# Other interleavings of the same steps: new order strings for all engines in both phases of a two-layer network

### Which function is being tuned?

```python
x = x + L0_attn(layernorm(x))            # short convolutions, gated delta rule, 4 heads, output gate
x = x + L0_xattn(layernorm(x), ctx_512)  # causally masked attention, then attention to ctx, 16 heads of 32, each with a gelu MLP
x = x + L0_ffn(layernorm(x))             # attention across sequences, 16 heads of 8, then top 2 of 8 experts
x = x + L1_attn(layernorm(x))            # causal attention, 16 heads of 8
x = x + L1_xattn(layernorm(x), ctx_512, itok)   # 8 expert MLPs, weighted by ctx_512 over the ids in itok
x = x + L1_ffn(layernorm(x))             # top 2 of 8 experts
```

### What was edited?

Only the strings in ORDER differ. Each generator still emits the same steps in the same sequence; what changes is how the steps of different generators follow each other in a queue. Compared place by place, other characters stand at these numbers of places:

| string | before | after | places that differ |
|---|---|---|---|
| one, pe | 1249 | 1253 | 553 |
| one, act | 992 | 996 | 243 |
| one, dve | 1248 | 1252 | 572 |
| one, pool | 528 | 532 | 273 |
| last, pe | 2224 | 2228 | 1203 |
| last, act | 1016 | 1021 | 512 |
| last, dve | 1153 | 1160 | 576 |
| last, pool | 668 | 678 | 382 |
| last, sp | 398 | 411 | 304 |

The strings are longer by one character for each generator; that character finds a generator at its end and emits nothing. The first line of some strings, from the diff:

```diff
 ORDER = {
     "one": {
         "pe":
-            "333000011122230113200110312200022031031101203220102100123013202101010201021213021013212132231132230003203003230321113310313001000103101122210011300311"
+            "330003112203121021300013112220000130213101232020102100123012302101010201021210321013212312312130223002303003121303213313010010002103101113022001130311"
...
         "act":
-            "000111222033301023001010103122112012202231331330322001102001230100210132112112323000023200321113031011003103100313222111012220201333023311312232300200"
+            "000212211330310023000110103122112012202231331330322001102001230100210312112113220300202300321113030111003101300322311211012220201333023311312203230200"
...
         "dve":
-            "000111022233312300110000112210001221022331000133301222330111210332220123012102010020001330320131023011110130212310310121003222020002112112101001030130"
+            "010301123202310321000002121001120231213012300031013222330111212302201323012102010002130033020311023011101302121310311021023022200002121111210010103030"
...
         "pool":
-            "001122330010100223100020011111220031122211220000220333030011133133111133222222223333303331000001111123222223303331000011001111000200011322330022001223"
+            "100123230002110002311001200012211210231120102202100230030333311311231113232222223333333030110000111123222322303330001110001111000020211220033233001102"
...
     "last": {
         "pe":
-            "110033101223320113201303011221020310110322131002011230122233003211013221021130303212012311300323221013311120200122333311120212230231331213113000001013"
+            "110033201123230113201303011221020313011022130100211230312223032011013212012130302321021131030223231133110120200122333311120201322302331132131103000101"
...
         "act":
-            "000111333122230112310103330021112102023030112231113001220001101133220222020333110112302220110333032221123330032233110011112233111100122222331112333311"
+            "001101333122231023110103330012112102203030112021311032100201130131322022202331100113202221100313303222112333003221311300212121331111023203221131233311"
...
         "sp":
-            "aaaaaaaaa222333277663262377676611bb15511a001522530236a51274430a310765a23045718804a8a410886a472550a3415614b0b8bb485360188082b8458037741b812803486725305"
+            "aaaaaaa2aab32273312736626360277766151b115a0515240233a2162530873a4a57a01243067168a0481540886a420545731a14b0b84b85b068883102875b80451b387214803458673210"
```

More of the change, by code:

```diff
@@ L171 @@
         "pe":
-            "333000011122230113200110312200022031031101203220102100123013202101010201021213021013212132231132230003203003230321113310313001000103101122210011300311"
-            "201012212001120333132031322122131200323020333033223000200113321201033130231111021123001032310301111222002101330231122320013213200023002332110003222311"
-            "130012013012213313003230231210121303220130322212033100102112021201033331231021203321131223132313200020230203201113210213021302130302303201310231231131"
@@ L175 @@
[L175 to L178, removed]
@@ L179 @@
-            "132021023031012312311103100130310222013230202110210133322321332213212100233002233033112312300212001003230323103211301102310013013032211210102012331232"
-            "0213222132001213323323322311232333332322233322333",
-        "act":
-            "000111222033301023001010103122112012202231331330322001102001230100210132112112323000023200321113031011003103100313222111012220201333023311312232300200"
[L183 to L188, removed]
@@ L189 @@
-        "dve":
-            "000111022233312300110000112210001221022331000133301222330111210332220123012102010020001330320131023011110130212310310121003222020002112112101001030130"
[L191 to L198, removed]
@@ new lines @@
+            "330003112203121021300013112220000130213101232020102100123012302101010201021210321013212312312130223002303003121303213313010010002103101113022001130311"
+            "203101222011031230132031231222131203020320333032330210020031321201033130231111120120031032301013111223200210103231102321023002131202300232130003221231"
+            "310102010312213303130023231201121302320132023221031300103211202203110331223101023321131223132313012002032020312031212012310302130302303201310231231103"
+            "130010130301222211120020133320133312302122103221202301333202313210300210230210033212303121312110301001303032211210020131231022312032021230201021023331"
@@ new lines @@
+            "023001223310111123030021033130302130312210312103222303201322123010202110212310331203120321321310213012320311303020223003230131213200210231203123031030"
+            "310321123103210101133200120121123202010133023221332123021123023023301203313103221320023031003202311031210110230103102303123210121101203222213010223021"
+            "321000103303300331212103012201013011210203133032132312123031032103210230103123220103233013201201321103022310212133203201311202300213023200213132012302"
+            "123021023031013221311011300130322012013231030212032103012322133231221212300203323330113221030212030100230331203211300112310013201303211213001210213230"
@@ new lines @@
+            "22132221230012133233233123123223333323022321333223233",
+        "act":
+            "000212211330310023000110103122112012202231331330322001102001230100210312112113220300202300321113030111003101300322311211012220201333023311312203230200"
+            "203330000313102101103121101210010323130111122020130223312210233021332000203032100110020223033112011012133313110123212013223032221020103322122220213330"
+            "303120323331330111231302002003211101201321312300210322300133131331202122200320132233301131012232000232313000103121300120112123001100133031122120301220"
+            "122332201332021201002330231230020001011310313201103313113102132121032323220221202332220120212313330203031313333011211323000200032301110221312132002310"
+            "312303011321311202222001022333331312123320020200313103010321301002101131200201103130331221121022102223201312230302130300203300001001302232011131011112"
+            "113103331232123033021203123222033130223230102232302103333021211331200102003021011321123212002130212033110133103222132002201322333133122132300202001331"
+            "300102031310021201130102001311320311211200220132323212332212113302332022333231333322232313233230",
@@ new lines @@
+        "dve":
+            "010301123202310321000002121001120231213012300031013222330111212302201323012102010002130033020311023011101302121310311021023022200002121111210010103030"
+            "033323012130311010211031323212121320021020303312303233112321020132032230133232332110310331200222101230321102330331110020320000032130021110110022030111"
+            "311000012203032110120332111123031231221021132222233230301233213230312222201303330200033221023120133030211113310321301210102130003002130131212101021123"
+            "202200300320121230132333011310132013230211312020232002213311303312132322122002132033032321231303033123122200321210030332133122110130000200020001332210"
+            "101103021123111000110331011010203203211013312322220211312223332102320212232133322313202303212230231333000301201030011332101113032131002031000102032311"
+            "211100321212120300002231210231311201332100133232301123221302002023310133323021123132122001322333302203121330033321122020121200333023113321212113200000"
+            "000033021111000023031001011012201130111003011221213310331331212221022223230133203333132220122332100223330203002031303222102103303211130113210012311001"
+            "023002301112132010121022122003020120321320011013333211313323021131221232020023033012201133331321222002213322003231333130013312332202021102030123133321"
+            "2101302010203321233111223322331223332223022333313320",
@@ L199 @@
         "pool":
-            "001122330010100223100020011111220031122211220000220333030011133133111133222222223333303331000001111123222223303331000011001111000200011322330022001223"
-            "300111111133221100003230022002111221131221133322333333222222223333033331000001111123222220003333311100001111000200113033220022122003311100331111211222"
-            "230000003002111221311223311223333333222222223333033331000001111123222220003333310011001111000002112203221003311100332211003311112200030030200222311122"
@@ L203 @@
-            "111223311223333333222222220333333331000001111123222220003333310011112322223333",
+            "100123230002110002311001200012211210231120102202100230030333311311231113232222223333333030110000111123222322303330001110001111000020211220033233001102"
+            "231101110013312011200203230200211222131112312233332332332222323233003333110000111122322322033033001001011111000201001303322220322013011000111113321212"
+            "023210000013022211212331112333232233332322222333033033100100111123222223033330010110010101100120220132302010110300113322310310111102200100303220222312"
@@ L204 @@
```

(71 more changed lines are left out.)

### What did one profiled run look like?

One profiled execution on the slowest core, in us unless ns is written; L12 is line 12 of the kernel. 1 busy time (PEld: TensorE's weight loads), 2 busy tenths in 40 slices (PEclk: granted clock), 3 DMA queues, 4 the chain that ended last, 5 costly groups with the idle time before them and its releaser, 6 DMA issues.

```text
span 2203.8 us, 67984 instructions
## 1 busy us (share of the span) xinstructions
PE 1897.0 (86%) x27216; PEld 1567.8 (71%) x27216; DVE 1541.1 (70%) x4317; ACT 1220.5 (55%) x2841; POOL 931.4 (42%) x1140
## 2 busy tenths in 40 slices
PE   6788898999988998899979778869499999999992
PEld 4666676767767777677757567768378888889981
DVE  7478688787887878789757656575597665864332
ACT  6346775577755686557856344434354554444551
POOL 2542336423354333543244535235574222226466
PEclk9999999999999999999999789979799999999996
DMA  4000000000000000000010032787210000107884
GB/s 148 6 6 2 1 2 6 6 1 2 2 6 5 2 2 2 6 6 2 2 40 7 15 79 60 213 167 219 88 37 20 7 7 4 47 23 191 229 226 119
DMA packets 98343, 110.72 MB, mean 50 GB/s; under 512 B 32048, under 2 KB 72496, under 8 KB 97520
## 3 DMA queue, kind: packets, MB, share of 16 engines
q1 hardware_dynamic: 88944, 87.73, 14.4%
q0 software_dynamic: 9088, 18.63, 3.5%
HBM read 89.73 MB, written 16.58 MB: 48 GB/s over the span
## 4 chain that ended last, share of the span: by engine, by line
PE 60%; DVE 16%; ACT 9%; issue 7%; POOL 5%; DMA 2%; POOLq 0%; SPq 0%; DVEq 0%; ACTq 0%
PE PS L2171 6%; PE PS L2150 5%; PE PS L1614 4%; PE PS L701 4%; PE PS L1620 4%; PE PS L1087 4%; POOL GOT L1772 3%; PE PS L1102 2%; PE PS L1076 2%; PE PS L1063 2%; PE PS L1187 2%; DVE mx L1081 2%; PE PS L1094 2%; PE PS L1204 2%; PE PS L1198 2%
## 5 line engine op out<-in xcount | busy, mean ns | idle before, releaser
L2185 ACT ACTIVATE wh<-PS,we 128x128 f32<-128x128 f32 x624 | 172.8, 382 | 188.8 <-PE PS L2150 188.2
L2039 POOL DMA_INDIRECT wx<-x,INV x156 | 151.9, 974 | 195.1 <-PE PS L2162 93.5
L1081 DVE TENSOR_REDUCE mx<-PS 128x8 f32<-128x512 f32 x256 | 174.9, 683 | 65.4 <-PE PS L1076 37.9
L667 POOL TENSOR_TENSOR xrs<-xrs,Cs 128x2 f32<-128x2 f32 x112 | 79.7, 712 | 323.9 <-DVE xrs L659 323.1
L1083 DVE TENSOR_TENSOR P<-PS,mx 128x512 f32<-128x512 f32 x256 | 176.9, 691 | 8.8
L2150 PE MATMUL PS<-wxT,we 128*128 128x128 f32 x1248 | 167.4, 280 | 12.2 <-issue 12.2
L1087 PE MATMUL PS<-Cs,P 128*128 128x128 f32 x1024 | 159.0, 288 | 19.9 <-ACT P L1509 13.9
L1650 ACT ACTIVATE eh<-PS 128x256 f32<-128x256 f32 x256 | 93.5, 384 | 131.1 <-PE PS L1614 129.6
L2150 PEld LDWEIGHTS PS<-wxT,we 128*128 128x128 f32 x1248 | 154.4, 195 | 15.7 <-issue 15.5
L1087 PEld LDWEIGHTS PS<-Cs,P 128*128 128x128 f32 x1024 | 119.7, 146 | 50.3 <-ACT P L1509 22.6
L1614 PE MATMUL PS<-exF,WX 128*128 128x256 f32 x512 | 149.7, 393 | 3.8 <-DVE X L1670 3.5
(11 more groups left out here) (357 smaller groups left out, 5103.8 us busy)
## 6 DMA issues: line engine op xcount, KB each, us to landing
we<-in_wf SPq DMA_DIRECT2D x78, 322.0 KB, 3.8
we<-in_wl SPq DMA_DIRECT2D x78, 322.0 KB, 3.8
yf<-wy SPq DMA_DIRECT2D x78, 64.0 KB
ys<-wy SPq DMA_DIRECT2D x78, 64.0 KB
R<-in_wa SPq DMA_DIRECT2D x1, 3072.0 KB, 14.7
wx<-x,INV POOLq DMA_INDIRECT x156, 4.1
X<-in_x SPq DMA_DIRECT2D x4, 512.0 KB, 14.9
WX<-in_wf SPq DMA_DIRECT2D x1, 2048.0 KB, 7.7
```

Source lines behind the costliest of these rows:

```text
L1081: e.tensor_reduce(A.mx[r], S3, AX, ALU.max).then_inc(*o.inc())
L2039: e.indirect_dma_start(out=WB[s].x[q // NS % NX], out_offset=None, in_=x1[k], in_offset=bass.IndirectOffsetOnAxis(ap=INV[k % NH][:, q - T0 ...
L2185: i = e.activation(B.h[:, 128 * f:128 * f + 128], ps(s, 1)[:, 128 * f:128 * f + 128], ACT.Relu, bias=w[:, 512 + f:513 + f])
```

### What were the times without the change?

| | |
|---|---|
| time, three runs | 2203.98, 2206.51, 2214.63 us; median 2206.51 |
| span of the profiled execution | 2203.8 us |
| mean granted TensorE clock | 0.960 |
| busy: TensorE, its weight loads | 1897.0, 1567.8 us |
| busy: VectorE, ScalarE, GpSimd | 1541.1, 1220.5, 931.4 us |
| ScalarE table loads | 97, 124.5 us |
| chain that ended last | PE 60%, DVE 16%, ACT 9%, issue 7%, POOL 5%, DMA 2% |

### What did the forecast say?

The prediction took TensorE to bound the kernel, busy for 1897.0 of 2203.8 us. A sixth of 114.1 us of waits was to go: 2206.5 - 19 = about 2188 us, with a range from 2150 to 2240 us.

### Did it help?

Run time went up by 5.7%.

The changed kernel takes 2335.41 us (median, 2323.47 to 2338.42) against 2208.53 us before, a ratio of 1.0568 with a 95% interval of 1.0536 to 1.0600: 126.9 us slower. The profiled execution has a span of 2333.5 us.

What follows compares the result with a forecast made beforehand.

Steps and rivals of the forecast that it cites:

- the work stays: Whole kernel: no instruction is removed or added, so TensorE's work stays as it is, busy for 1897.0 us.
- ScalarE's table loads: ScalarE: 97 loads of 1283 ns, whose number depends on step order; the estimate kept that number unchanged.
- twenty cuts of ScalarE's runs of equal functions: ScalarE: twenty cuts, two loads each at 1.28 us, half of them on the chain, 26 us.
- worst case: All five queues out of step and ScalarE's runs cut: 2245 us; slower was given a chance of 0.28.
- the step from short waits to a gain: TensorE's listed waits: swaps over a few places can hide or make one; a sixth was estimated to go, 19 us.
- 114.1 us: TensorE's listed waits for ScalarE and VectorE, 22.6 + 18.9 + 19.1 + 14.8 + 13.9 + 24.8 us, within idle time orders can reach.
- six waits that it added up: TensorE's waits for ScalarE and VectorE: 22.6, 18.9, 19.1, 14.8, 13.9 and 24.8 us, mostly in pieces of one to four us.
- the spare time of the feeders: VectorE 70%, ScalarE 55%, GpSimd 42% busy: moves of their steps were counted among those that cost nothing.
- many moves cost nothing: All queues: many moves carry a slot's empty step or a step of an engine with time to spare, at no cost.
- the case on the other side: Queues out of step: ScalarE's cuts 26 us, TensorE's new waits 13 us, 2245 us; chance of slower 0.28.
- ten new waits of 1.3 us: TensorE meeting steps that are not ready: ten new waits of about 1.3 us, another 13 us.

### Why was the prediction wrong?

**The main cause.** The new orders put steps that TensorE needs soon behind steps that nobody waits for, or behind steps that are not ready themselves. TensorE, which had little idle time in phase one (141.5 of 1131.5 us), waits there for over one us 58 times instead of 38, and runs at the lower clock for 80 us instead of 24. Of the 129.7 us by which the two profiled executions differ, 84.0 us lie in phase one: 54.5 us of idle time and 29.5 us of longer matmuls. The runs bear it out: VectorE's order of phase one changed alone cost 64.6 us, and 26 short stretches of it, those in which TensorE's new waits begin, cost 48.0 us alone, while the other 162 changed stretches cost 21.4 us. With VectorE's order alone, 15 of the 23 matmuls with over 0.9 us of new idle time ahead of them waited for VectorE, and 7 for ScalarE behind VectorE. That VectorE's late results come from steps put in front of them was read in two places of the timelines, not in each.

**Right: what bounds the kernel; right only in part: that the work stays.** The prediction said that TensorE bounds it and that only its idle time and ScalarE's table loads could move. TensorE is still the busiest engine, and the 27216 matmul records and 97 table loads of 1283 ns are the same after. The twenty cuts of ScalarE's runs of equal functions that its worst case feared, with 26 us, did not occur at all. But that the work stays as it is held only for the instructions: TensorE's busy time for them grew from 1897.0 to 1947.4 us.

**Wrong: the step from short waits to a gain.** The prediction took 114.1 us of TensorE's waits for ScalarE and VectorE as what orders can reach, and estimated that a sixth of it, 19 us, would go. The whole got 126.9 us slower. The prediction had no row for the direction: a list of waits shows what an order leaves exposed, and nothing of what it hides. The new order exposed waits that had been hidden. Of TensorE's matmuls in phase one, those that waited over 0.15 us for VectorE went from 66 with 50.1 us to 95 with 85.3 us (one of 9.1 us at the start left out, where one of 8.5 us for a DMA stood before), and those that waited for ScalarE from 113 with 70.8 us to 133 with 89.7 us. A sum of the exposed waits alone tells what a better order could gain, and does not forecast another one.

**Wrong: the 114.1 us themselves.** Of the six waits that it added up, four are of weight loads, not of matmuls, and the 13.9 us for which matmuls of line 1087 waited for P lie almost wholly (13.91 of 13.94 us in the trace) within the 22.6 us of the weight loads of the same line. TensorE's matmuls stood idle in 75.1 us of the six. The pieces are mostly under one us and not of one to four us: 34 of 117 reach one us. And only two of the six waits, 19.1 + 18.9 = 38.0 us, lie in phase one, where two thirds of the loss arose.

**Wrong: the spare time of the feeders.** The prediction counted moves on VectorE, busy for 70% of the span, among those that cost nothing. VectorE's share in phase one is 883.0 of 1131.5 us, 78%, and what matters is when a result comes, not how busy its engine is: where TensorE came to a product of line 1166 at 298.4 us and had to wait for zo until 300.87 us, VectorE was busy for all of that wait, but with two softmax pairs (lines 1081 and 1083) ahead of zo instead of one, and it had come to them late in part because it had stood 1.38 us before a copy (line 1440) that was not ready. ScalarE's, VectorE's and GpSimd's orders of phase one changed together, TensorE's being that of before, cost 74.4 us, VectorE's alone 64.6 us.

**Half right: many moves cost nothing.** In VectorE's string 439 of 608 swapped pairs cost 21.4 us, about 0.05 us each. But the other 169 cost 0.28 us each, and nothing in the prediction set the two kinds apart.

**Too small: the case on the other side.** It named the right mechanism, queues out of step, and priced it with ten new waits of 1.3 us, 13 us. With VectorE's order of phase one alone, 23 matmuls of TensorE had over 0.9 us more idle time ahead of them, 39.8 us in all. So the case came to 2245 us where 2335.4 us were measured, and it stood as the less likely one.

**Missing: the clock.** No term of the sum held it. The clock records of the traces show 24 us at 1.2 GHz in phase one before, in 7 stretches, and 80 us after, in 17. At that clock 16 matmuls of line 1052 took 3.68 us, against 1.95 us for 16 of them at 2.4 GHz in the kernel before, so the 56 us more give up to 56 x (1 - 1.95 / 3.68) = 26 us, near the 29.5 us of longer busy time (an estimate from these numbers). A place of the kernel after, by the view of windows (stretch, length, busy us of TensorE, its weight loads, VectorE, ScalarE and GpSimd, granted clock, DMA share, GB/s) and then by the timeline of TensorE:

```profile
970.00:992.00 22.00, 16.67 (x266) 12.04 (x265) 17.18 (x50) 9.44 (x20) 14.23 (x20) 0.84 0.02 5
992.00:1005.00 13.00, 12.73 (x114) 9.33 (x115) 5.79 (x13) 1.27 (x4) 3.43 (x3) 0.50 0.03 7
```

```profile
991.24 0.44 PE L677 MATMUL PS<-Cs,zo 128*128 128x128 f32 x2 [2.73 <-DVE zo L663]
...
992.46 3.68 PE L774 MATMUL PS<-kq,km 96*64 96x128 f32 x32 [0.27 <-DVE km L965]
...
1000.88 3.68 PE L1052 MATMUL PS<-R,zy 128*64 128x256 f32 x16
```

And line 1052 in the kernel before, in phase one:

```profile
658.94 1.95 PE L1052 MATMUL PS<-R,zy 128*64 128x256 f32 x16 [1.45 <-DVE zy L1278]
```

TensorE stood idle for 5.3 of 22 us, where the clock was 0.84 in the mean, the last long time for 2.73 us, and then worked 12.73 of 13 us at a clock of 0.50, which is 1.2 GHz. That such idle times are what lowered the clock is read from places like this one; no run changed the clock alone. The Trainium skill, TensorE: Matmul & The Clock Gate, section "A second HAM failure mode: psum-queue depth-cycling", tells of a kernel in which short, frequent idles between groups of matmuls made the clock go up and down; the trace agrees, with 7 stretches at the lower clock before and 17 after in phase one, and a mean clock of 0.99 and 0.97.

**In order.** With VectorE's order changed alone, a step of 0.68 us whose operands were there stood behind one that waited 2.00 us for GpSimd, and TensorE waited 3.79 us for it. The Trainium skill, TensorE: Matmul & The Clock Gate, section "Architectural detail: the array is 16× 32×32, not 1× 128×128", calls the queues of ScalarE and VectorE strictly first in, first out; the trace agrees.

**What stays open.** TensorE's order of phase one alone (but for two steps, 3 places and 1 place earlier) cost 58.5 us and the other three 74.4 us, but all four together 87.6 us. So TensorE's own order costs as well, and which of its moves do was not looked at. Whether the changed queues fit each other better, or late operands merely overlap with delays that are there already, was not told apart. ScalarE's and GpSimd's orders were not tried alone. The 26 stretches of VectorE's order also hold more swapped pairs each than the 162 (6.5 against 2.7), so place and distance of the moves are not told apart. The last phase's orders cost 39 us, the changed kernel less the one with phase one changed alone; that they do so in the same way is argued from the trace (24.9 us more idle, 20.8 us more busy), not shown by a run.

### What carries over to other kernels?

In a kernel whose bounding engine is busy nine tenths of a stretch and is fed through in-order queues, the order of a feeder is part of the critical path even where the feeder has a fifth of its time to spare: judge a swap by who waits for the step that moves back, and by how far ahead of its use its result came. The list of waits tells what the present order fails to hide; before taking it as room for gain, read a few places of the timeline for how closely results come ahead of their use (in one place read here the operand was there 0.06 us before its matmul began). And count new waits of TensorE at more than their length where the clock may fall behind them: here 54.5 us of them came with 29.5 us of slower matmuls.

### What was not expected of the hardware?

In phase one TensorE's clock fell to 1.2 GHz in 17 places after instead of 7, also where TensorE had not stood idle for long: in the 22 us ahead of one such place its longest wait was 2.73 us and it was busy for 16.67 us, some of them at the lower clock already. With the 162 stretches of VectorE's order changed that cost little, TensorE was idle for 13.0 us more than before and the clock stayed at 0.99; with the 26 others, it was idle for 29.5 us more, the clock was 0.97, and busy time rose by 23.0 us. So nearly half of what those 26 stretches cost in phase one (23.0 of 52.5 us) came as slower matmuls, not as waits.
